# Linear attention on one core: scores three steps ahead in four PSUM banks, and a ring of two banks for the other products

### Which function is being tuned?

```python
# x: (4, 1024, 256), 16 heads of 16
q, k, v, u = jnp.split(x @ W_qkvu.T, 4, axis=-1)
q, k = silu(heads(q)), silu(heads(k)); v = heads(v)
def step(kv, inp):                      # over blocks of tokens
    qi, ki, vi = inp
    past = jnp.einsum('bhmd,bhde->bhme', qi * q_decay, kv)
    qk = jnp.einsum('bhmd,bhsd->bhms', qi, ki) * diag_decay      # score, scaled
    diag = jnp.einsum('bhms,bhse->bhme', qk, vi)                 # weigh
    kv = block_decay * kv + jnp.einsum('bhsd,bhse->bhde', ki * k_decay, vi)
    return kv, past + diag
o = o * rsqrt(mean(o * o, -1) + EPS)
return (u * o) @ W_out.T
```

### What does the change do?

Scores run three steps ahead instead of two, in the banks 0, 1, 2 and 5, with four buffers for the scaled scores. Bank 5 leaves the ring of the other products, which keeps banks 6 and 7. The matmuls and their operands are the same.

```diff
-        steps += [("score", s, *pairs[0]), ("score", s, *pairs[1])]
+        steps += [("score", s, *pairs[n]) for n in range(3)]
         for n, (half, c, par) in enumerate(pairs):
-            if n + 2 < len(pairs):
-                steps.append(("score", s, *pairs[n + 2]))
+            if n + 3 < len(pairs):
+                steps.append(("score", s, *pairs[n + 3]))
...
-    ring = Ring((5, 6, 7))
+    ring = Ring((6, 7))
...
-            L.scored = sb("scored", [P, 3, HU * P], F32)
+            L.scored = sb("scored", [P, 4, HU * P], F32)
...
+        SCORES = (0, 1, 2, 5)
...
-                    pe.wait_ge("s_decayed", n - 2)
+                    pe.wait_ge("s_decayed", n - 3)
...
-                        m = e.matmul(bank[n % 3][:, j * P:(j + 1) * P], L.k_stack[:, half, h, c * P:(c + 1) * P],
+                        m = e.matmul(bank[SCORES[n % 4]][:, j * P:(j + 1) * P], L.k_stack[:, half, h, c * P:(c + 1) * P],
...
-                                     L.scored[:, n % 3, j * P:(j + 1) * P], start=par == 0 and not carried, stop=par == 1, skip_group_check=True)
+                                     L.scored[:, n % 4, j * P:(j + 1) * P], start=par == 0 and not carried, stop=par == 1, skip_group_check=True)
...
-                    dve.wait_ge("o_sum", n - 2)
-                    e.tensor_tensor(L.scored[:, n % 3, :].rearrange("p (h t) -> p h t", h=HU), bank[n % 3].rearrange("p (h t) -> p h t", h=HU),
+                    dve.wait_ge("o_sum", n - 3)
+                    e.tensor_tensor(L.scored[:, n % 4, :].rearrange("p (h t) -> p h t", h=HU), bank[SCORES[n % 4]].rearrange("p (h t) -> p h t", h=HU),
```

### What did one profiled run look like?

One profiled execution on the slowest core, in us unless ns is written; L12 is line 12 of the kernel. 1 busy time (PEld: TensorE's weight loads), 2 busy tenths in 40 slices (PEclk: granted clock), 3 DMA queues, 4 the chain that ended last, 5 costly groups with the idle time before them and its releaser, 6 DMA issues.

```text
span 1306.7 us, 21995 instructions
## 1 busy us (share of the span) xinstructions
PE 1189.9 (91%) x8248; PEld 558.3 (43%) x8248; DVE 716.3 (55%) x1421; ACT 907.7 (69%) x1316; POOL 433.5 (33%) x408
## 2 busy tenths in 40 slices
PE   5779989898699799899979999999999999989997
PEld 2445555555456466666621112222222222246665
DVE  2238777777769898778823112323222321276766
ACT  5223344433187787533369999999999999988984
POOL 3335465555045344356661000001000100045552
PEclk9879999999899999999989999999999999999999
DMA  9999999999110000014210111111011000000001
GB/s 269 143 130 158 138 154 157 154 127 135 26 38 1 1 2 1 4 42 136 81 52 25 41 29 41 45 33 33 26 33 33 25 25 26 1 1 18 33 34 49
DMA packets 74167, 81.62 MB, mean 62 GB/s; under 512 B 8252, under 2 KB 62268, under 8 KB 74044
## 3 DMA queue, kind: packets, MB, share of 16 engines
q1 hardware_dynamic: 74056, 80.16, 31.7%
HBM read 54.96 MB, written 25.17 MB: 61 GB/s over the span
## 4 chain that ended last, share of the span: by engine, by line
PE 31%; ACT 19%; issue 17%; POOL 5%; DVE 2%; ACTq 0%; DVEq 0%; POOLq 0%
ACT prob L1777 17%; PE psum L961 7%; POOL prob L1542 4%; PE psum L1276 4%; PE psum L1245 4%; PE psum L981 4%; PE psum L1758 3%; PE psum L1747 2%; PE psum L1719 2%; PE psum L1255 1%; PE psum L614 1%; POOL v_all L1538 1%; DVE x L396 1%; PE psum L968 1%; PE psum L946 0%
## 5 line engine op out<-in xcount | busy, mean ns | idle before, releaser
L1777 ACT ACTIVATE prob<-psum 128x1024 f32<-128x1024 f32 x512 | 472.2, 1224 | 6.4 <-PE psum L1747 3.5
L1758 PE MATMUL psum<-prob,v_all 128*32 128x512 f32 x2048 | 274.1, 607 | 0.0
L1747 PE MATMUL psum<-q_stack,k_stack 51*128 51x512 f16 x1024 | 187.7, 389 | 25.2 <-issue 3.1
L1747 PEld LDWEIGHTS psum<-q_stack,k_stack 51*128 51x128 f16 x1024 | 45.0, 93 | 295.7 <-ACT prob L1777 278.7
L1793 DVE STREAM_TRANSPOSE turned<-psum 128x512 f32<-128x512 f32 x32 | 23.0, 717 | 236.4 <-PE psum L1758 236.4
L961 PE MATMUL psum<-xT,w_first 128*128 128x512 f16 x512 | 121.4, 382 | 9.4 <-ACT gate L1002 5.1
L1171 POOL TENSOR_TENSOR total<-total,square_h 128x512 f32<-128x512 f32 x56 | 82.3, 1470 | 120.6 <-ACT square_h L1022 118.4
L549 PE MATMUL psum<-xT,w_qkvu 128*128 128x512 f32 x192 | 99.1, 645 | 9.4 <-DMA w_qkvu<-in_w_qkvu 9.4
L474 POOL TENSOR_TENSOR tq_diff<-tq_mag,tq_raw 128x512 f32<-128x512 bf16 x8 | 9.3, 1165 | 279.1 <-DVE tq_mag L461 279.1
L729 DVE TENSOR_TENSOR scored<-psum,decay 128x512 f32<-128x512 f32 x128 | 85.4, 681 | 29.2 <-PE psum L578 29.0
L1376 POOL TENSOR_TENSOR hidden<-gate 128x512 f32<-128x512 f32 x64 | 73.3, 1146 | 79.8 <-ACT gate L1297 73.5
(11 more groups left out here) (180 smaller groups left out, 2001.9 us busy)
## 6 DMA issues: line engine op xcount, KB each, us to landing
parts_dram<-parts SPq DMA_DIRECT2D x32, 384.0 KB, 3.8
q_stack<-parts_dram SPq DMA_DIRECT2D x96, 128.0 KB, 7.9
k_stack<-parts_dram SPq DMA_DIRECT2D x96, 128.0 KB, 8.6
parts_dram<-parts SPq DMA_DIRECT2D x32, 256.0 KB, 2.8
q_stack<-parts_dram SPq DMA_DIRECT2D x96, 64.0 KB, 2.1
k_stack<-parts_dram SPq DMA_DIRECT2D x96, 64.0 KB, 2.1
xT<-in_xT SPq DMA_DIRECT2D x8, 512.0 KB, 8.1
x<-in_x SPq DMA_DIRECT2D x4, 1024.0 KB, 12.1
```

The lines of the kernel that those rows point to most:

```text
L1747: m = e.matmul(pairs[r][:, h * N:(h + 1) * N], A.k_stack[head_rows(h), s, pair, kb * P:(kb + 1) * P], A.q_stack[head_rows(h), s, pair, th ...
L1758: m = e.matmul(out_bank(n)[j * HP:(j + 1) * HP, :], v_all[:, b * TB + kb, unit * HU + j, :], A.prob[:, n % 3 * 2 + j // 2, j % 2 * N:(j % ...
L1777: e.activation(A.prob[:, buf, :], pairs[k % 3][:, :], ACT.Exp, scale=SCORE_SCALE).then_inc(signals["a_exp"], 1)
```

### How long did it take before?

| what | value |
|---|---|
| time before, median of 3 | 1307.25 us (1307.05 to 1307.82) |
| the profiled execution: its time, its span | 1308.87 us, 1306.7 us |
| busy in the span: TensorE, ScalarE, VectorE, GpSimd | 91%, 69%, 55%, 33% |
| 160 to 320 us: TensorE busy, VectorE busy | 145.1 us, 123.8 us of 160 |
| granted clock in 160 to 200 and in 200 to 320 us | 0.96, 1.00 of full speed |

### Did it help?

About level: a run takes 0.46% more time than it did.

| what | before | changed |
|---|---|---|
| median of 13 runs each, taken together | 1307.05 us | 1312.01 us (1308.21 to 1319.3) |
| ratio to before, with its 95% interval | 1 | 1.0046 (1.0028 to 1.0064) |
| the profiled execution: time, span | 1308.87 us, 1306.7 us | 1308.97 us, 1306.9 us |

The kernel became slower by 5 us. The two profiled executions do not show it in their spans, 1306.7 and 1306.9 us: the execution traced after the change is one of its fastest, and the one traced before (1308.87 us) is slower than all of its 13 timed runs (1304.75 to 1308.48 us). So the loss has to be read from stretches that are alike in both, not from the spans.

The account below looks back on a forecast made before the run. The prediction took TensorE to set the pace in the linear attention's steady part, with its large waits for VectorE. Ring +10 and lead -3 made +7 us, 1314 us, trimmed to 1313 us for waits at segment starts; range 1303 to 1322 us.

Parts of the forecast that it names:

- VectorE runs late in the middle of a segment, and the third bank hides it: Linear attention, segment's middle: VectorE runs late by microseconds, and the third ring bank hides most of that.
- The rival, that two banks are too few whatever VectorE does besides: Follow-up with quantization moved out: transpose and states follow too closely for two banks; 4 to 7 us slower than its partner.
- The transpose will wait for the output product's bank, and the next output product for the transpose's: Followed segment: transpose moves from 113.26 to 114.79 us, 1.5 us later; next output product from 115.31 to 116.99 us.
- 1.7 us a segment, six segments, 10 us for the ring: Linear attention: with two ring banks each such segment leaves some 1.7 us later, old group-sum wait included; six make 10 us.
- The longer lead gives back 3 us: Segment starts: a fourth score moves into the first weighing's wait, some 0.5 us with issue gap; 3 us less over seven segments.
- The sum, +10 - 3 = +7 us, and so 1313 us: Whole kernel: ring cost less lead's gain gives 1314 us; some delay vanishing in waits at segment starts makes it 1313 us.
- The way to the faster side: Linear attention: ring waits shrink, deeper lead removes about half of 11.4 us, giving 1302 us; faster by over 0.2% had 0.18.

### Why was the prediction right?

The forecast was 1313 us, slower by 6 us; measured were 1312.01 us and 5 us, with a ratio of 1.0046 (1.0028 to 1.0064). The main cause is the ring of two PSUM banks in which all products but scores and outputs take turns: with that ring alone, the scores left as before, the kernel took 1319.49 us against 1307.93 us, 11.6 us more.

- *VectorE runs late in the middle of a segment, and the third bank hides it.* Right, and shown. Before the change an output product that ended at 228.84 us was read from 233.06 us. With the weight quantization moved out of the segments VectorE read three of four output products of a segment within 0.05 us of their end, no matmul waited for VectorE any more between 120 and 330 us, and the change cost 1.6 us (1401.45 against 1399.85 us, intervals overlapping) instead of 5 to 7.5. The rival, that two banks are too few whatever VectorE does besides, would have left 4 to 7 us and the waits of the transposes; four runs each do not exclude 4 us by their times, but those waits are gone. The move also took the quantization's group sums out of the ring's order, so it does not separate the two for the wait of an output product for the transpose.
- *The transpose will wait for the output product's bank, and the next output product for the transpose's.* Right, both. In the segment followed they waited 0.90 and 0.63 us; in later ones 1.2 and 0.6.
- *1.7 us a segment, six segments, 10 us for the ring.* The mechanism was right, the size was not. At full clock the ring alone made a segment longer by 1.31 us (39.70 against 38.39 us), about 8 us in six. The forecast took two waits at their full length from one segment. It left out that the earlier output products wait too (5.6 us in eight waits between 120 and 330 us with the ring alone) and the states (4.2 us in six, of which 1.4 us in three stood there before), and on the other side that TensorE, held at the ring, waits less for scores afterwards. These errors went against each other. The kernel as a whole lost 11.6 us; where the other 3.7 us lie is open. The mean granted clock over its runs was 0.970 against 0.972 before, and in the traced one a segment early in the stage took 53.1 us against 49.5 us, at a granted clock of 0.84 against 0.87 between 80 and 120 us. By the spread of single runs told below, 0.002 of clock would be some 2 to 3 us, an estimate; whether the ring lowered the clock, no run shows.
- *The longer lead gives back 3 us, by one score moved into a wait at a segment's start, some 0.5 us a segment.* The place was right, the size too large. From the ring alone to the whole change a segment at full clock became shorter by 0.38 us in one trace and 0.23 us in the other, some 1.4 to 2.3 us in six, and the first weighing's wait fell from 0.72 to 0.50 us. Before the change that wait was 1.17 us; most of its fall came with the ring of two alone. The 4.0 us between the medians (1319.49 and 1315.46 us on the same chip) look nearer to the forecast, but their mean granted clocks were 0.970 and 0.973, which may account for as much. At the segment's start VectorE stands still for 2.44 us behind GpSimd's update of the state with either lead, and the scores come behind that.
- *The sum, +10 - 3 = +7 us, and so 1313 us.* That it came within 1 us of the measured time is in part luck: both terms were too large, and they have opposite signs. A segment was to become 1.2 us longer (7 us in six); at full clock it became 1.08 and 0.93 us longer in two traces.
- *The way to the faster side: the deeper lead removes half of the 11.4 us of waits for scaled scores.* They did fall, to 5.1 us, and yet the time rose. With the ring of two alone, without any longer lead, they fell to 3.9 us: TensorE was held at the ring instead, and reached the weighings later. The waits moved; they were not won.
- *The clock*, of which the forecast said nothing, did not make the difference. At full clock a segment was 1.08 and 0.93 us longer in two traces of the changed kernel, and its mean granted clock beside the kernel before was 0.973 against 0.972. But it spreads the runs (1309.89 us at 0.976, 1320.48 us at 0.968) and made the two traced spans equal, 1306.7 and 1306.9 us: between 80 and 200 us the granted clock had a mean of 0.93 in the trace before and of 0.97 in the one after.

### What carries over to other kernels?

What the third bank was worth here was set by how late its reader came (4.2 us), not by how long the reading took (0.47 us). Before taking a bank from a ring, compare the end of each product in the timeline with the start of the instruction that reads it, and count the distance in takers. A wait that shrinks in the table of waits is a gain only if the waiting engine comes to it no later than before; so time a whole period of the loop at the same clock. Adding up the engine's waits in a fixed window is no substitute: between 120 and 330 us TensorE's waits for VectorE came to 22.4 us before and to 23.1 us with the ring of two alone, a kernel that took 11.6 us more. The Trainium skill, in "Perfetto Trace Analysis", section "Optimization Strategy", says that the same gap recurring on the engine that should be saturated can mean too little room for the next tile; the first transpose's wait of 1.2 us in each of five segments between 120 and 330 us after the change is such a gap, and with the ring reduced alone it stood there too (6.9 us in five waits), so the room was the cause.

### What did the runs show of the hardware?

TensorE's granted clock differed from run to run of one and the same kernel enough to hide the change in a single pair of traces. In the changed kernel, eight runs beside each other lay between 1309.89 us (mean clock 0.976) and 1320.48 us (0.968), while five segments in a row at full clock agreed within 0.13 us in one trace (39.34, 39.26, 39.34, 39.30 and 39.39 us).
